# The passage between attention and feed-forward: tile work placed ahead of the last image, last additions spread over four steps

### What does this kernel compute?

```python
h = _L0_tok_ref(x, L0_tok_W, L0_tok_b)                       # 64 x 196 x 192
h = jnp.concatenate([jnp.broadcast_to(cls_tok, ...), h], axis=1)   # 64 x 197 x 192
h = h + _L0_attn_ref(_layernorm(h), ...)
h = h + _L0_ffn_ref(_layernorm(h), ...)

# attention: every operand is rounded to 16 levels
qkv = fake_quant(x, sx1, zx1) @ fake_quant(ww1, sw1, zw1).T
dots = einsum('bhnd,bhmd->bhnm', fake_quant(q), fake_quant(k)) * scale
out  = einsum('bhnm,bhmd->bhnd', fake_quant(softmax(dots)), fake_quant(v))
return fake_quant(out, sx2, zx2) @ fake_quant(ww2, sw2, zw2).T + bb2

# feed-forward: bitlinear = rmsnorm, rows quantised by their own maximum, ternary weights
h = bitlinear(x, w_in, g_in)            # 192 -> 1024
up, gate = jnp.split(h, 2, axis=-1)
y = silu(gate) * up
return bitlinear(y, w_out, g_out)       # 512 -> 192
```

### What does the change do?

Three edits. First, each engine's step of a tile gets parts that can be called apart. The first inner products of tile 0 (part "h" of step 3) and their silu and gated product are placed ahead of `image_step(B + 2)` on TensorE and ScalarE, and ahead of the rest of step 3 on VectorE; those of tile 1 (part "h" of step 4) and their silu are placed between `image_step(B + 3)` and `image_step(B + 4)`. The transposes of steps 3 and 4 move with them. The dummy matmuls of `image_step(B + 2)` are four behind tile 0's inner products instead of twelve. Second, GpSimd issued the four additions of the last two images in one run between steps 5 and 6; now it issues one in each of steps 5 to 8, between the powers of that step and its multiplications; the loads of tiles wait accordingly (`t < 12`). Third, in attention step 2 the load of image 6 is issued behind the loads and stores of the softmax sums instead of ahead of them.

```diff
         def wait_added(eng, t):
-            last = (256 * (t + 1) - 1) // N if t < 8 else B - 1
+            last = (256 * (t + 1) - 1) // N if t < 12 else B - 1
...
-                if exists(b, 4):
+                if exists(b, 4) and b != 2:
                     wait_apart(sp, full["v"], 4 * (b + 1))
                     load_xT(b + 4)
...
+                if b == 2:
+                    wait_apart(sp, full["v"], 4 * (b + 1))
+                    load_xT(b + 4)
...
             # ScalarE: parts t (turned tiles to SBUF), s (silu), y and x (rounding), q (squares)
-            pairs(pair_step, 0, 2)
+            pairs(pair_step, 0, 1)
+            pair_step(2, 0, 2, "t")
+            pair_step(3, 1, 3, "s")
+            pair_step(2, 0, 2, "x")
             images(image_step, B + 2, B + 2)
-            pairs(pair_step, 3, EARLY - 1)
-            images(image_step, B + 3, B + 4)
-            over_pairs(act, pair_step)
+            pair_step(3, 1, 3, "txq")
+            images(image_step, B + 3, B + 3)
+            pair_step(4, 0, 0, "s")
+            images(image_step, B + 4, B + 4)
+            pair_step(4, 0, 0, "tyxq")
+            over_pairs(act, pair_step, 5)
...
             # GpSimd: parts r and x (powers), g (multiplication by g_out)
+            def add_attention(image, par, t):
+                t0, r = TOK[t]
+                wait_apart(pool, evac["y"], image + 1)
+                pool.dma_start(h_res[bass.ds(image, 1), t0:t0 + r, :].rearrange("a n d -> (a n) d"),
+                               att[0:r, par, t, :], accum_op=ALU.add).then_inc(s_added[par], 16)
...
             images(image_step, B + 1, B + 1)
-            pairs(pair_step, 3, 5)
-            images(image_step, B + 2, B + 3)
-            over_pairs(pool, pair_step, 6)
+            pair_step(3, 1, 3, "g")
+            pair_step(3, 1, 3, "x")
+            pair_step(4, 0, 0, "rxg")
+            for t in range(5, 9):
+                pair_step(t, t % 2, t % 4, "rx")
+                add_attention(B - 2 + (t - 5) // 2, (t - 5) // 2, (t - 5) % 2)
+                pair_step(t, t % 2, t % 4, "g")
+            over_pairs(pool, pair_step, 9)
...
             # VectorE: part g is the gated product of L1042, m all the rest
             images(image_step, B + 2, B + 2)
-            pairs(pair_step, 3, EARLY - 1)
+            pair_step(3, 1, 3, "g")
+            pair_step(3, 1, 3, "m")
             images(image_step, B + 3, B + 3)
             over_pairs(dve, pair_step)
...
             # TensorE: x (turn tile t-2), h (inner products of tile t-3), f (dummy matmuls)
-                    if b in (B + 1, B + 2):
+                    if b == B + 1:
                         pe.wait_ge(s_exp, U1 * B)
                         keep_busy(3, 12)
...
             pairs(pair_step, 0, 2)
+            pair_step(3, 1, 3, "h")
+            keep_busy(4, 4)
+            pair_step(3, 1, 3, "x")
             images(image_step, B + 2, B + 2)
-            pairs(pair_step, 3, EARLY - 1)
-            images(image_step, B + 3, B + 4)
+            images(image_step, B + 3, B + 3)
+            pair_step(4, 0, 0, "h")
+            pair_step(4, 0, 0, "x")
+            images(image_step, B + 4, B + 4)
             pe.wait_ge(evac["y"], B)
-            over_pairs(pe, pair_step)
+            pair_step(4, 0, 0, "f")
+            over_pairs(pe, pair_step, 5)
```

More of the change, by code:

```diff
@@ L638, in _, with pair_step @@
             act.wait_ge(s_stage_free, 4)
-            def pair_step(t, par, q):
+            def pair_step(t, par, q, parts="tsyxq"):
                 pair, oth = pair_of(t), 1 - par
-                if pair(2) == pair(5) == (128, 2):
+                if "t" not in parts:
+                    pass
+                elif pair(2) == pair(5) == (128, 2):
                     act.wait_ge(s_t["xT_summed"], t - 1)
@@ L660, in pair_step @@
                            .then_inc(s_t["yT_read"], 1)
-                if at := pair(3):
+                if "s" in parts and (at := pair(3)):
                     r, n = at
@@ L668, in pair_step @@
                                        scale=ft[0:r, (q + 2) % 4, 0, a:a + 1]).then_inc(s_t["silu"], 1)
-                if at := pair(4):
+                if "y" in parts and (at := pair(4)):
                     r, n = at
@@ L676, in pair_step @@
                     ins.then_inc(s_t["yi"], 1)
-                if at := pair(1):
+                if "x" in parts and (at := pair(1)):
                     r, n = at
@@ L684, in pair_step @@
                     ins.then_inc(s_t["xi"], 1)
-                if at := pair(3):
+                if "q" in parts and (at := pair(3)):
                     r, n = at
@@ L766, in image_step, with pair_step @@
                 if has_unit(b, -4 * U1):
[L767 to L774, removed]
+                    for t in range(2):
+                        add_attention(b - 4, par, t)
+            def pair_step(t, par, q, parts="rxg"):
                 pair, oth, g = pair_of(t), 1 - par, nc.gpsimd
-                if at := pair(4):
+                if "r" in parts and (at := pair(4)):
                     r, n = at
@@ L781, in pair_step @@
                         .then_inc(s_t["y_rms"], 1)
-                if at := pair(0):
+                if "x" in parts and (at := pair(0)):
                     r, n = at
@@ L790, in pair_step @@
                         .then_inc(s_t["x_rms"], 1)
-                if at := pair(3):
+                if "g" in parts and (at := pair(3)):
                     r, n = at
@@ L959, in _, with pair_step @@
                     dve.wait_ge(s_wdeq4, 3)
-            def pair_step(t, par, q):
+            def pair_step(t, par, q, parts="mg"):
                 pair, oth = pair_of(t), 1 - par
@@ L964, in pair_step, with gated @@
                 step = s_t["step"]
+                def gated():
+                    if at := pair(3):
+                        rr, nn = at
+                        for a in range(nn):
+                            dve.wait_ge(s_t["silu"], 2 * (t - 3) + a + 1)
+                            wait(dve, s_t["yg"], 2 * (t - 4) + a + 1)
+                            if a == 0:
+                                wait(dve, s_t["square"], t - 3)
+                            v.scalar_tensor_tensor(yy[0:rr, a, 0:HID], psum[0:rr, 2 * a, :], ft[0:rr, (q + 2) % 4, 0, a:a + 1],
+                                                   silu[0:rr, a, :], ALU.mult, ALU.mult).then_inc(s_t["y"], 1)
                 def factors(phase):
@@ L1001, in centre @@
                             ins.then_inc(s_t["zc"], 1)
+                if "m" not in parts:
+                    gated()
+                    return
                 if at := pair(0):
@@ L1034, in pair_step @@
                 factors(3)
[L1035 to L1043, removed]
+                if "g" in parts:
+                    gated()
                 if at := pair(5):
@@ L1295, in y_turned, with pair_step @@
                     pe.wait_ge(s_t["yT_read"], t - NPAIR)
-            def pair_step(t, par, q):
+            def pair_step(t, par, q, parts="xyhof"):
                 pair, oth = pair_of(t), 1 - par
-                if at := pair(2):
+                if "x" in parts and (at := pair(2)):
                     r, n = at
@@ L1318, in pair_step @@
                     last.then_inc(s_t["yT_summed"], 1)
-                if at := pair(3):
+                if "h" in parts and (at := pair(3)):
                     r, n = at
@@ L1338, in pair_step @@
                     last.then_inc(s_t["o_summed"], 1)
+                if "f" not in parts:
+                    return
                 if not isinstance(t, int) or EARLY <= t <= NPAIR + 2:
```

### What did one profiled run look like?

The page is one execution under the profiler, slowest core; times in us unless marked ns, Lnnn a source line. Parts: engine busy times, 40 slices in busy tenths (PEclk is TensorE's granted clock), DMA queues, the critical chain, the costliest instruction groups (busy, mean ns, idle before and its releaser), DMA issues.

```text
span 1194.0 us, 32030 instructions
## 1 busy us (share of the span) xinstructions
PE 1108.2 (93%) x11210; PEld 674.9 (57%) x11210; DVE 1056.6 (88%) x2028; ACT 923.6 (77%) x1832; POOL 466.1 (39%) x498
## 2 busy tenths in 40 slices
PE   7999999889999999999999999999867888888887
PEld 6999998445555555555555555555534444444444
DVE  7687666599999999999999999999887999999996
ACT  0000001889999999999999999999637999999997
POOL 5644344302211223221111232221236777766774
PEclk9999999999999999999999999999879999999999
DMA  8998998445655566556555655555532333333332
GB/s 292 313 314 249 316 306 236 137 138 150 152 150 150 131 147 156 145 150 150 145 150 147 141 150 151 149 151 143 146 98 64 105 101 101 103 99 99 99 95 71
DMA packets 157284, 187.87 MB, mean 157 GB/s; under 512 B 42864, under 2 KB 118464, under 8 KB 156928
## 3 DMA queue, kind: packets, MB, share of 16 engines
q1 hardware_dynamic: 115680, 156.92, 42.2%
q0 software_dynamic: 15936, 10.88, 9.4%
q10 hardware_dynamic: 25536, 18.31, 4.8%
HBM read 143.11 MB, written 36.12 MB: 150 GB/s over the span
## 4 chain that ended last, share of the span: by engine, by line
PE 73%; ACT 10%; issue 7%; DMA 3%; DVE 3%; POOL 2%; SPq 1%; ACTq 1%; DVEq 0%; POOLq 0%
PE psum L1139 14%; PE psum L1197 12%; PE psum L1260 12%; PE psum L1230 7%; PE psum L1200 7%; PE psum L1213 6%; PE psum L1247 6%; PE psum L1326 5%; ACT yi L674 3%; ACT zi L682 2%; ACT big L667 2%; PE psum L1306 1%; PE psum L1316 1%; DMA big<-xt 1%; POOL big L797 1%
## 5 line engine op out<-in xcount | busy, mean ns | idle before, releaser
L1075 DVE TENSOR_TENSOR pi<-big 128x2364 int16<-128x2364 f32 (+1 forms) x128 | 333.8, 2608 | 13.5 <-DMA big<-z_row 13.0
L769 POOL DMA_DIRECT2D h_res<-att x128 | 146.8, 1301 | 492.7 <-ACT att L601 484.0
L625 ACT ACTIVATE big<-psum 128x788 f32<-128x788 f32 (+1 forms) x384 | 330.3, 862 | 5.1 <-PE psum L1247 2.8
L587 ACT ACTIVATE qki<-psum 128x394 int16<-128x394 f32 x384 | 172.4, 508 | 25.5 <-PE psum L1200 13.8
L1139 PE MATMUL psum<-big 128*128 128x192 f32 (+1 forms) x1128 | 185.0, 327 | 2.3 <-DMA big<-xt 2.0
L1139 PEld LDWEIGHTS psum<-big 128*128 128x128 f32 (+1 forms) x1128 | 180.3, 188 | 5.5 <-DMA big<-xt 2.6
L1260 PE MATMUL psum<-big,sa_hot 128*32 128x197 f32 (+1 forms) x3072 | 168.2, 336 | 0.6 <-DVE zt L1099 0.6
L587 ACT ACT_TABLE_LOAD x1 | 1.3, 1283 | 189.5 <-PE psum L1200 189.5
L797 POOL TENSOR_TENSOR big<-big,goutb 128x512 f32<-128x512 f32 (+1 forms) x99 | 123.8, 1270 | 59.5 <-DVE big L1042 59.4
L1247 PE MATMUL psum<-qkb 64*128 64x197 bf16 (+1 forms) x1536 | 128.9, 246 | 1.3 <-DVE qkb L860 1.3
L596 ACT ACTIVATE vi<-psum 128x384 int16<-128x384 f32 (+1 forms) x256 | 115.7, 529 | 4.0 <-PE psum L1200 3.7
(11 more groups left out here) (109 smaller groups left out, 1812.6 us busy)
## 6 DMA issues: line engine op xcount, KB each, us to landing
big<-z_row SPq DMA_DIRECT2D x192, 394.0 KB, 5.0
big<-xt SPq DMA_DIRECT2D x98, 384.0 KB, 4.7
tin<-h_res SPq DMA_DIRECT2D x49, 192.0 KB, 3.0
tres<-h_res SPq DMA_DIRECT2D x49, 192.0 KB, 2.5
out<-oo SPq DMA_DIRECT2D x49, 192.0 KB, 2.6
h_res<-big ACTq DMA_DIRECT2D x84, 96.0 KB, 4.5
h_res<-att POOLq DMA_DIRECT2D x64, 96.0 KB, 3.4
x_int<-big ACTq DMA_DIRECT2D x84, 64.0 KB, 4.4
```

The source lines that it names most:

```text
L587: act.activation(qki[:, k, :, :], psum[:, bank, 0:2 * N] .rearrange("p (c n) -> p c n", c=2), ACT.Copy, scale=factor[(F_Q, F_K)[b % 2]])\
L625: act.activation(ex[0:r, tri, t, 4 * g:4 * g + 4, :].rearrange("p (a h) n -> p a h n", a=2), psum[0:r, 2 * t:2 * t + 2, 0:2 * N] .rearrang ...
L769: pool.dma_start(h_res[bass.ds(b - 4, 1), t0:t0 + r, :].rearrange("a n d -> (a n) d"), att[0:r, par, t, :], accum_op=ALU.add).then_inc(s_a ...
L1075: v.tensor_tensor(pi[0:r, t, :, 0:N], ex[0:r, it, t, :, :], zb[0:r, ip, :, :], ALU.mult).then_inc(s_pi, 1)
```

### How long did it take before?

| what | value |
|---|---|
| median of 3 runs | 1193.98 us (1191.64 to 1194.19) |
| the profiled execution | 1195.78 us, span 1194.0 us |
| busy, share of the span | PE 93%, DVE 88%, ACT 77%, POOL 39% |
| VectorE's gated product (L1042), first start in steps 3, 4, 5 | 891.31, 899.37, 905.66 us |
| the same in steps 6, 7, 8, 9 | 914.70, 920.52, 927.33, 933.16 us |
| 885 to 895 us | PE busy 7.42 of 10 us, granted clock 0.65 and 0.66 |
| 895 to 910 us | granted clock 1.00 |
| 910 to 915 us, 915 to 920 us | DVE busy 1.47 and 4.84 of 5 us; granted clock 1.00 and 0.73 |

### What was expected?

No engine was seen as full where the change acts: VectorE's softmax work bounds until about 886 us, then closed rounds of waits, 5.83 us a step. Gains of 3.7 + 2.8 = 6.5 us give 1187.5 us, range 1184 to 1192.5.

### What happened to the run time?

Run time stayed within half a per cent, down by 0.4%.

The changed kernel takes 1190.45 us in the median of 13 runs (1188.38 to 1193.17) against 1194.57 us before: a ratio of 0.996 (95% interval 0.9944 to 0.9977), 4.1 us faster by the medians. Its profiled execution took 1193.17 us with a span of 1191.4 us; it is the slowest of the 13, and the part of its trace ahead of the edit explains that: the first softmax product of VectorE starts at 241.20 us against 238.18 us before (237.4 to 240.2 in the six other traces here), and VectorE's clip of values was already 2.9 us late at 229.27 us, ahead of every edit. So the traces are compared from a landmark inside: the last softmax product of VectorE (`pi<-big`, 69 rows), at 879.99 us before and at 882.18 us after.

A forecast was written before the change was run, and what follows sets the result against it.

The forecast's parts named there:

- The run of additions: Steps 5 to 9: spreading GpSimd's four additions saves 4.2 us of waits and late steps, 3.7 us net.
- the four spread additions: Steps 5 to 8: each, about 0.9 us, falls where GpSimd idles 0.91 us; 0.5 us charged for all four.
- a closed round of waits through four engines: Tile steps behind the last image: VectorE, GpSimd, ScalarE and TensorE wait in turn, 5.83 us a step; shifting step 9 shifts the end.
- The passage: From the last image's softmax work into the tile steps: gated product of step 4 near 896.5 instead of 899.37, gain 2.8 us.
- moving TensorE's output projection of image 61 behind the transposes: In the passage: this projection and a transpose now stand ahead of the last values on TensorE, a cost of about 1.5 us.
- the last clip near 891 us: End of the last image: VectorE clips the last values near 891 us instead of 893.96, with tile 0's product early.
- The load of a tile: In the passage: the load of tile 4 waits for step 3's later centring, counted against the gain without its own size.
- The moved load in attention step 2: Attention step 2: moving this load was taken as worth nothing.
- The way to a slower time: Passage and steps with additions: 4 us lost in the passage, the run's gain used up, 1197 us; chance of slower 0.07.

### Why was the prediction right in its direction and too high in its size?

**The main cause of the outcome.** The kernel became 4.1 us faster (ratio 0.996, interval 0.9944 to 0.9977) because GpSimd no longer issues the last four additions to HBM in one run of 3.65 us. VectorE stood 3.53 us behind that run for a power, and ScalarE, the fullest engine of these steps, stood 2.93 us behind VectorE. In the traces the four steps from 5 to 9 went from 27.50 to 23.50 us. With that edit alone they took 23.32 us and the kernel 1190.13 us against 1195.8 (ratio 0.9948, interval 0.9929 to 0.9967); with the new passage alone they took 27.42 us and the kernel 1195.53 us (ratio 0.9993, not told from 1). So the whole measured gain is had by the additions alone.

**The run of additions, forecast 3.7 us net: right, a little low.** Both parts of it were there: the step that was 3.2 us too long, and a later one 1.0 us too long, for which TensorE had come back from the idle time at a lower clock. Charging 0.5 us for the four spread additions was too much: with the edit alone the four steps took 5.85, 5.82, 5.82 and 5.83 us, as a step without an addition. Each addition of 0.94 us lies in time in which GpSimd had waited 0.91 us for VectorE.

**The reason given for it was only half right.** The prediction saw no engine full where the change acts, called every tile step behind it a closed round of waits through four engines, and took from this that what shifts step 9 shifts the end. The conclusion held (260.8 and 261.0 us from step 9 to the end). The reason did not: in the regular steps (1000 to 1100 us) ScalarE is busy 98.44 of 100 us, in both kernels, so the 5.83 us of a step are its work. The run of additions cost what it did because ScalarE stood idle for it: 4.18 us between 905 and 935 us before, 0.46 us in the changed kernel. The spread additions cost next to nothing because they left it busy. This is read from the traces; no run took work off ScalarE.

**The passage, forecast 2.8 us: this is the term that was mis-sized.** The prediction put the gated product of step 4 near 896.5 us, 16.5 us behind the last softmax product; it came 17.85 us behind it, instead of 19.38 before, and of those 1.5 us 0.9 were left at step 5. The early product did what it was to do, step 3's came 3.5 us sooner. Three costs were not in the sum.

First, moving TensorE's output projection of image 61 behind the transposes was charged as 1.5 us on TensorE, but not that VectorE may not overwrite `ob` before that projection has read it, and so stood 1.60 us with the tile work queued behind. In the trace before, the last clip had already waited 0.19 us for such a projection, that of image 62. With the projection put back alone, step 4 came 16.23 us behind the last softmax product.

Second, GpSimd's multiplication of tile 0 now ran beside VectorE's small arithmetic, and a product of two 128x4 operands took 2.12 us instead of 0.16; with GpSimd's two parts swapped alone it took 0.16 us, and step 4 came at 16.63 us. With both edits it came at 14.94 us, 1.6 us sooner than forecast.

Third, the dummy matmuls of step 4 ran at the low clock (3.60 us instead of 1.89), and step 5 came 24.73 us behind the last softmax product. In the three kernels with one or both orders put back they took 1.90 us, and step 5 came at 21.95, 22.30 and 20.61 us; 1.2 us of each of these gains are the clock. What decides the clock there stays open: behind about the same idle time the eight matmuls took 3.60 us in the kernel with the new passage alone (1.49 us idle) and 1.90 us in the one with GpSimd's parts swapped (1.46 us idle). With both orders put back the kernel took 1185.52 us against 1196.21 (ratio 0.9912, interval 0.9894 to 0.9929).

The forecast of the last clip near 891 us, 11.0 us behind the last softmax product, failed for the first two reasons: 13.4 us in the changed kernel, 10.6 with both put back.

For the second cost the Trainium skill has the rule, in "SBUF — State Buffer", section "SBUF: two separate sides": VectorE and GpSimd share a pair of ports, which is held exclusively for a whole instruction, and a VectorE instruction with two SBUF inputs takes it against a GpSimd operation that reads SBUF. By that rule the trace agrees in kind: the product started 1.06 us after GpSimd's first multiplication, and ended only 0.03 us after the second. It was held under both, not under one instruction; the two overlap in the trace (the second starts at 892.68, the first ends at 893.39), so whether the ports were free in between can't be read from it.

The load of a tile, which the prediction also saw waiting until step 3 had centred its tile, held up nothing: VectorE's statistics of steps 4 and 5 start without idle time (896.07 and 901.36 us).

**The passage before was no fixed number.** The prediction took its length from one trace. Three traces of the old order gave 25.67, 27.32 and 23.87 us, by where the clock fell to half speed and whether the last clip met GpSimd's multiplication (1.48 us instead of 0.58). In the third the additions were spread as well, which acts behind this stretch. Two of the new order gave 24.73 and 24.52 us. So a gain of about 1 us can't be told from the spread, and the kernel times say the same.

**The moved load in attention step 2, forecast as nothing: nothing showed.** From the first to the last softmax product it took 641.4 to 642.3 us in four traces with the old place and 640.1 to 643.3 us in four with the new one. It was not run alone.

**The way to a slower time** (TensorE waits over 2 us for the transposes ahead of the last values and runs the passage at the low clock, and each addition lengthens its step by its full 0.9 us) did not come about. That wait was 1.30 us, and tile 1's inner products ran at full clock (1.90 us); only the dummy matmuls behind a later wait of 1.93 us ran at the low one. No step with an addition was longer than 6.02 us.

**Two slips in the numbers.** From 899.37 to 896.5 us it is 2.9 us, taken as 2.8. And 4 us lost with nothing gained is 1198 us from 1193.98, not 1197. Neither bears on the outcome.

### What carries over to other kernels?

Work of an engine that is far from full still costs nearly its full length if it is issued in one block and the fullest engine ends up waiting for it (here 3.65 us of GpSimd, 39% busy, cost 3.2 us at once). Cut it into pieces no longer than that engine's own wait in each step, and place each in that wait. Read from the trace which engine stands still meanwhile; it says what the block costs. When a piece is moved on one engine, ask which buffer it reads and who waits to overwrite it: the price appears on the other engine. In a stretch whose length changes from trace to trace by more than the gain, take it from several traces before forecasting a microsecond there.

### What did the runs show of the hardware that was not expected?

A VectorE instruction of 0.16 us was held 2.12 to 2.18 us under two GpSimd multiplications of 128x512, in three kernels in the same place, and ended 0.02 to 0.03 us after the second of them, not after the first; with the multiplications moved off it, it took 0.16 us in two kernels. The clip of 128x1182 from int16 to bf16 (0.58 us) took 1.55, 1.48, 1.19 and 0.77 us where one of the same multiplications had started before it. In the kernel with the spread additions alone the clip started 0.16 us ahead of the second multiplication: it kept its 0.58 us, and the multiplication took 1.54 us instead of 1.27. In the changed kernel VectorE's statistics of 128x192 and its maximum of 128x384 beside them kept their usual 0.61 and 0.53 us.

The same TensorE work in the passage was granted full speed in one run and the lower level in another of the same kernel: the inner products of tile 1 took 1.89 us in one trace of the kernel before (granted clock 1.00) and 3.41 us in the other (0.70), with the same 0.58 us of idle time ahead of their transposes, and the second passage was 1.65 us longer.
